# Self-attention's q, k and v projections as three products of rounded halves

**Trace summary.** The page is one execution under the profiler, slowest core; times in us unless marked ns, Lnnn a source line. Parts: engine busy times, 40 slices in busy tenths (PEclk is TensorE's granted clock), DMA queues, the critical chain, the costliest instruction groups (busy, mean ns, idle before and its releaser), DMA issues.

```text
span 1706.6 us, 36660 instructions
## 1 busy us (share of the span) xinstructions
PE 1579.7 (93%) x12007; PEld 1266.2 (74%) x12007; DVE 999.6 (59%) x2345; ACT 921.6 (54%) x2422; POOL 946.2 (55%) x1018
## 2 busy tenths in 40 slices
PE   5999999999999999999999999988661999999996
PEld 4777777777777777777777777765431999999996
DVE  4455667667666666767667666665433555555542
ACT  3554656556565555656556465553221666666652
POOL 3455555565555546555565555554113677777764
PEclk9999999999999999999999999998655999999998
DMA  4102212123121222212123121222204344444332
GB/s 122 66 22 85 85 42 88 48 72 105 38 83 41 87 70 68 87 41 86 47 72 101 42 79 35 82 67 66 81 21 143 86 98 98 103 99 96 50 45 26
DMA packets 131872, 122.44 MB, mean 72 GB/s; under 512 B 32832, under 2 KB 122816, under 8 KB 131776
## 3 DMA queue, kind: packets, MB, share of 16 engines
q1 hardware_dynamic: 115392, 104.33, 19.9%
q0 software_dynamic: 16384, 16.86, 6.0%
HBM read 69.89 MB, written 42.60 MB: 66 GB/s over the span
## 4 chain that ended last, share of the span: by engine, by line
PE 80%; DVE 8%; issue 4%; ACT 3%; DMA 2%; POOL 1%; SPq 1%; DVEq 0%; POOLq 0%; ACTq 0%
PE dense L353 8%; PE dense L354 7%; PE dense L355 7%; PE scores L429 7%; PE dense L554 7%; PE attn_out L510 6%; PE dense L361 5%; PE scoresT L473 4%; PE attn_out L528 3%; PE scoresT L490 3%; DVE self_neg_max L1214 3%; PE attn_out L353 3%; PE attn_out L354 3%; PE attn_out L355 3%; PE scores L448 2%
## 5 line engine op out<-in xcount | busy, mean ns | idle before, releaser
L1667 POOL TENSOR_SCALAR P_rows<-P_rows,rcx 128x256 f32<-128x256 f32 x512 | 466.2, 927 | 243.1 <-DVE rcx L1222 242.6
L900 ACT ACTIVATE P_rows<-scores,neg_max 128x256 f32<-128x256 f32 x512 | 235.9, 473 | 92.4 <-DVE neg_max L1206 92.4
L1206 DVE TENSOR_REDUCE neg_max<-scores 128x2 f32<-128x512 f32 x256 | 165.0, 687 | 114.5 <-PE scores L429 114.4
L1214 DVE TENSOR_REDUCE self_neg_max<-scores 128x2 f32<-128x512 f32 x256 | 164.2, 684 | 78.5 <-PE scores L448 78.1
L924 ACT ACTIVATE PT<-scoresT 128x512 f32<-128x512 f32 x256 | 139.1, 598 | 54.4 <-PE scoresT L490 53.1
L1538 DVE TENSOR_TENSOR Hl<-hid,Hh 128x512 fp32r<-128x512 f32 x128 | 86.0, 693 | 137.9 <-ACT Hh L1082 137.9
L909 ACT ACTIVATE PT<-scoresT 128x512 f32<-128x512 f32 x128 | 77.2, 603 | 162.9 <-PE scoresT L473 162.9
L1736 POOL DMA_INDIRECT out_rows<-ys,idx x64 | 113.5, 1773 | 48.3 <-DVE ys L1554 30.3
L429 PE MATMUL scores<-KT,QT 64*128 64x256 f32 x1024 | 137.0, 385 | 3.5 <-DVE self_neg_max L1214 1.4
L510 PE MATMUL attn_out<-PT,Vx 128*64 128x256 f32 x1024 | 139.6, 394 | 0.0
L473 PE MATMUL scoresT<-ident,P_rows 128*128 128x128 f32 x1024 | 136.5, 276 | 0.1
(11 more groups left out here) (246 smaller groups left out, 4346.0 us busy)
## 6 DMA issues: line engine op xcount, KB each, us to landing
self_q<-self_q_rows SPq DMA_DIRECT2D x128, 96.0 KB, 2.6
self_k<-self_k_rows SPq DMA_DIRECT2D x128, 96.0 KB, 2.5
self_q_rows<-q_parts_hi SPq DMA_DIRECT2D x64, 128.0 KB
self_k_rows<-k_parts_hi SPq DMA_DIRECT2D x64, 128.0 KB
w1s<-in_L_ffn_w SPq DMA_DIRECT2D x8, 1024.0 KB, 5.3
w2s<-in_L_ffn_w SPq DMA_DIRECT2D x8, 1024.0 KB, 8.0
xt<-in_x SPq DMA_DIRECT2D x16, 256.0 KB, 3.4
ct<-in_ctx SPq DMA_DIRECT2D x16, 256.0 KB, 2.6
```

Source lines behind the costliest of these rows:

```text
L900: last = act.activation(PN[:, r, s, q, :], bank(Sn[s])[:, q, :], ACT.Exp, bias=nm[:, q, h:h + 1], accum_out=den[:, r, 2 * s + q:2 * s + q ...
L1206: dve.tensor_reduce(nm[:, :, 2 * t + s], bank(Sn[s]), AX_X, ALU.max, negate=True)\
L1214: dve.tensor_reduce(nmy[:, :, HT * (t // 4) + 4 * s + t % 4], bank(Sn[s]), AX_X, ALU.max, negate=True).then_inc(scores_free[s], 1)
L1667: last = pool.tensor_scalar(PN[:, t % 2, s, q, :], PN[:, t % 2, s, q, :], rcx[:, t % 2, 2 * s + q:2 * s + q + 1], None, ALU.mult)
```

**Starting point.**

| what | before |
|---|---|
| time, median of 3 | 1708.84 us |
| the profiled execution's own time | 1708.31 us |
| its span in the trace | 1706.6 us |
| TensorE busy | 1579.7 us (93%) |
| VectorE busy | 999.6 us (59%) |
| ScalarE busy | 921.6 us (54%) |
| GpSimd busy | 946.2 us (55%) |
| chain that ended last: TensorE, VectorE, ScalarE | 80%, 8%, 3% |
| mean granted TensorE clock | 0.957 |

**Computes.**

```
h = layer_norm(x)                                  # (16, 256, 256)
h = layer_norm(h, ln1_g, ln1_b)                    # gain and bias per feature
q = ((h @ wq + bq) * 16 ** -0.5).reshape(b, s, 16, 16)
k = (h @ wk + bk).reshape(b, s, 16, 16)
v = (h @ wv + bv).reshape(b, s, 16, 16)
p = softmax(einsum("bqhd,bkhd->bhqk", q, k))
o = einsum("bhqk,bkhd->bqhd", p, v) @ wo + bo
```

**Modification.** The input `tf` and the weights of the three projections are held as pairs of halves. For each batch VectorE copies `tf` into a rounded high half and subtracts it for the low half (`norm_split`), between two steps that it had before; TensorE's jobs multiply high by high, low by high and high by low. The weights land in buffers that the loop uses later, and ScalarE and VectorE split them once, at the end of the first iteration. The output projection (`swo`) stays plain fp32.

```diff
--- before.py
+++ after.py
@@ -99,7 +99,9 @@
 
         Wqs, Wks, Wvs = (pair(n, [P, KD, H * HD]) for n in ("Wq", "Wk", "Wv"))
         Wos = sa("Wo", [P, HT, D])
-        swqs, swks, swvs, swos = (sa(n, [P, KD, D]) for n in ("swq", "swk", "swv", "swo"))
+        swos = sa("swo", [P, KD, D])
+        swqs, swks, swvs = (pair(n, [P, KD, D]) for n in ("swq", "swk", "swv"))
+        nT = pair("norm_T", [P, KD, S])
         QT, KT = sa("QT", [P, HT, S]), sa("KT", [P, HT, S])
         Vx = sa("Vx", [P, TT, H, HD])
         ZC = sa("inputs_T", [P, 8, S], F32R)
@@ -183,7 +185,8 @@
 
         ld_w = [sem(f"ld_wt{k}") for k in range(3)]
         ld_qkb, ld_small, ld_x, ld_c, ld_r = sem("ld_qkb"), sem("ld_small"), sem("ld_x"), sem("ld_c"), sem("ld_r")
-        w_hi, w_lo = sem("w_hi"), sem("w_lo")
+        w_hi, w_lo, sw_hi, sw_lo = sem("w_hi"), sem("w_lo"), sem("sw_hi"), sem("sw_lo")
+        norm_hi, norm_halves = sem("norm_hi"), sem("norm_halves")
         pool_consts, pool_rest = sem("pool_consts"), sem("pool_rest")
         zeroed = [sem("table0_zeroed"), sem("table1_spare")]
         spare_zeroed, spare_ready = sem("spare_zeroed"), sem("spare_ready")
@@ -237,6 +240,7 @@
             ((wide(pt_flat), by_row(Wv.rearrange("m h d -> m (h d)"))),
              split(wide(pt_flat), [m[:, :, :] for m in Wvs])),
         ]
+        sw_parts = [(q_parts[0], swqs), (q_parts[1], swks), (k_parts[0], swvs)]
         SMALL = 11
 
         blk = whole.enter_context(nc.Block())
@@ -353,6 +357,14 @@
             pe.matmul(outp, a(lhs[0]), b(rhs[0]), start=start, stop=False)
             pe.matmul(outp, a(lhs[1]), b(rhs[0]), start=False, stop=False)
             return pe.matmul(outp, a(lhs[0]), b(rhs[1]), start=False, stop=stop)
+
+        def project_3(pe, job, lhs, rhs):
+
+            for j in range(2):
+                for k in range(KD):
+                    last = three(pe, bank(dense(job))[:, j, :], lhs, rhs, lambda m: m[:, k, j * P:(j + 1) * P],
+                                 lambda m: m[:, k, :], k == 0, k == KD - 1)
+            last.then_inc(dense_full[dbank[job]], 1)
 
         def project_f32(pe, job, lhs, rhs):
 
@@ -568,13 +580,13 @@
                 return
             wait_dense(pe, job, i)
             if job == "P2q":
-                pe.wait_ge(*is_free("P2T", i))
+                pe.wait_ge(norm_halves, i)
                 if first(i - 1):
-                    pe.wait_ge(ld_self, 80)
+                    pe.wait_ge(sw_lo, 1)
             if job == "P2v":
-                project_f32(pe, job, tf, swvs)
+                project_3(pe, job, nT, swvs)
             else:
-                project_f32(pe, job, swqs if job == "P2q" else swks, tf)
+                project_3(pe, job, swqs if job == "P2q" else swks, nT)
 
         def pe_P3aT(pe, i):
             if not has(i - 2):
@@ -1038,6 +1050,11 @@
                 ot(i, 7)
 
                 neg_y(i, 0)
+                if first(i):
+                    act.wait_ge(ld_self, 80)
+                    for src, (h, _) in sw_parts:
+                        last = act.activation(h[:, :, :], src[:, :, :].bitcast(F32), ACT.Copy)
+                    last.then_inc(sw_hi, 1)
 
             iterations(act, body)
 
@@ -1265,6 +1282,15 @@
                 dve.wait_ge(*is_full("XOm", i))
                 dve.tensor_tensor(xb[:, :, :], bank(dense("XOm")), xb[:, :, :], ALU.add)\
                    .then_inc(dense_free[dbank["XOm"]], 1)
+
+            def norm_split(i):
+                if not has(i - 1):
+                    return
+                dve.wait_ge(*is_free("P2T", i))
+                dve.tensor_copy(nT[0][:, :, :], tf[:, :, :]).then_inc(norm_hi, 1)
+                dve.wait_ge(norm_hi, i)
+                dve.tensor_tensor(nT[1][:, :, :], tf[:, :, :], f32(nT[0][:, :, :]), ALU.subtract)\
+                   .then_inc(norm_halves, 1)
 
             def P2_lo(i, job):
                 if not has(i - 1):
@@ -1402,6 +1428,7 @@
                 y_max(i, 6)
 
                 xt_out(i, 2)
+                norm_split(i)
                 k(i, 0)
                 x_max(i, 4)
                 router(i - 3, 1)
@@ -1456,6 +1483,11 @@
                 y_max(i, 4)
                 ln2_apply(i - 2)
                 XO_add(i)
+                if first(i):
+                    dve.wait_ge(sw_hi, 1)
+                    for src, (h, low) in sw_parts:
+                        last = dve.tensor_tensor(low[:, :, :], src[:, :, :].bitcast(F32), f32(h[:, :, :]), ALU.subtract)
+                    last.then_inc(sw_lo, 1)
 
             iterations(dve, body)
 
@@ -1812,8 +1844,9 @@
             for a, ids in enumerate((no_ids, spare_ids)):
                 sp.dma_start(slot_d[a].rearrange("(p c) a -> p (c a)", p=P), ids).then_inc(zeroed[a], 16)
             sp.dma_start(out[T:T + SPARE, :].rearrange("(t p) d -> p t d", p=P), O2[:, :, :]).then_inc(spare_zeroed, 16)
-            for dst, src in ((Wos, Wo.rearrange("h d n -> (h d) n")), (swqs, swq), (swks, swk), (swvs, swv), (swos, swo)):
-                sp.dma_start(dst[:, :, :], by_row(src)).then_inc(ld_self, 16)
+            for dst, src in ((Wos[:, :, :], Wo.rearrange("h d n -> (h d) n")), (swos[:, :, :], swo),
+                             *((m[:, :, :].bitcast(F32), w) for (m, _), w in zip(sw_parts, (swq, swk, swv)))):
+                sp.dma_start(dst, by_row(src)).then_inc(ld_self, 16)
 
             def place_shifts(i, half):
                 if not has(i - 1 - half):
```

**Estimate beforehand.** TensorE was taken to set the pace, with short regular waits for VectorE. -6.4 us, plus half of 0 to 5.1 and half of 0 to 2, was put at about -3 to -4 us: 1705.0 us, range 1699 to 1711.

**Outcome.** Run time stayed within half a per cent, down by 0.37%.

The changed kernel takes 1703.31 us, the median of six runs, against 1709.04 us of the kernel before in six runs: a ratio of 0.9963 (95% interval 0.9951 to 0.9975), 5.7 us faster. Its profiled execution took 1704.28 us, with a span of 1702.5 us and a mean granted clock of 0.957, that of before.

A forecast was written before the change was run, and what follows sets the result against it.

The forecast's parts named there:

- the q job's gain is lost: Cross-attention q projection: its 0.20 us saving is lost, as TensorE stops behind it 0.41 us for self_neg_max.
- the k and v jobs' gains count: k and v projections: 0.20 us saved per job, 2 x 0.20 x 16 batches = 6.4 us gained.
- the k job's gain counts because the job comes after the wait: k projection, behind the wait for self_neg_max: its 0.20 us saving per batch counts.
- The delay by the input split: VectorE ahead of the cross maximum: rounding copy and subtraction delay the chain up to 0.32 us a batch, 5.1 in all.
- The one-time split of the weights: Splitting the weights costs VectorE three more operations once, at most 2 us.

**Why the prediction came out near the time, and which terms were off.**

The main cause of the 5.7 us: the k and v projections became shorter, and behind them TensorE meets no wait that grows, so their savings shorten every batch; the q projection became shorter too, but behind it TensorE stops for a result of VectorE, the maximum over the self-attention scores, and that saving is lost in the stop. A batch falls from 73.25 to 72.87 us. From the first to the last of the 16 transposes that need this maximum, one a batch, the changed kernel takes 1053.6 us and the kernel before 1060.3. That gains 6.7 us; 0.9 us are lost ahead of the first, so at the last the changed kernel is 5.8 us ahead (1244.40 against 1250.18 us in the traces).

- That the q job's gain is lost: right. It takes 1.63 us in place of 1.93, and the stop behind it grows from 0.41 to 0.82 us. With q alone put back to plain fp32 a batch takes 72.89 us, that of the changed kernel; with q alone rounded it takes 73.35 us, no less than before.
- That the k and v jobs' gains count: right, and the size, 0.20 us a job, was too small. It was read from a cross-attention job of the same shape, against the plain k job. Measured are 0.23 us for k with the transpose ahead of it and 0.30 us for v, (0.23 + 0.30) x 16 = 8.5 us and not 6.4. Leaving out batches that a late transfer or a faster rounding copy sets apart, a batch took 73.13 to 73.17 us with v alone put back and 72.82 to 72.84 in the changed kernel; with k put back as well it took 73.34 to 73.36.
- That the k job's gain counts because the job comes after the wait: right, and as far as the runs show only for that. With the transpose moved behind the k job the stop vanished and the batch stayed at 72.81 us, because the next step waited 1.01 us for a later VectorE copy on the same chain.
- The delay by the input split, forecast at up to 0.32 us a batch with half of it taken (2.6 us in all): too large. The split goes into idle time and pushes the chain by 0.12 to 0.13 us where the rounding copy takes 0.72 us and by nothing where it takes 0.43. The copy took over 0.6 us in 8 of 16 batches, which makes about 1 us in all. The forecast set full durations (1.38 us) against idle time (1.06 us). But VectorE's operations, when they follow at once, start before the one ahead has ended: in the changed kernel the rounding copy starts at 547.05 us, and the copy ahead of it runs from 546.45 for 0.69 us. So the stretch from that copy to the cross maximum grew only from 2.62 to 2.76 us, although the copy and the subtraction took 0.73 and 0.69 us. With the split moved behind the cross maximum (and q plain) the stop went from 0.53 back to 0.41 us.
- The one-time split of the weights, at most 2 us with half of it taken: near. VectorE does three subtractions of 0.68 us each ahead of the first copy of the second iteration. The changed kernel is 0.49 us later than the one before at the step ahead of them and 0.96 us later at the first transpose behind them, although the first batch's k and v jobs should by then have saved 0.53 us: 0.47 + 0.53 = 1.0 us. This is an estimate, since other stops differ there too (ahead of the first k job 0.83 us against 0.42).

So 8.5 - 1 - 1 = 6.5 us are accounted for, against 5.8 us in the traces at the end of the attention part and 5.7 us in the medians. Of the difference 0.49 us are the lateness that the changed kernel has already ahead of the weights' split, for a reason that no run shows. With it the terms fit up to the fourteenth of those transposes: 14 x 0.53 - 1 - 1 - 0.49 = 4.9 us, measured 5.0. At the last two, where the pipeline empties, the lead is uneven, 3.3 and then 5.8 us, and no term says why.

The nearness of the forecast is in part luck. Its own terms, -6.4 + 2.6 + 1, make -2.8 us or 1706.0; it wrote -3 to -4 us and 1705.0, and no term stands behind that extra microsecond. Measured against the -2.8 us, the gain was taken too small by 2.1 us and the delay too large by 1.6 us; the 0.8 us that lie between the account and the medians go the other way, and so the 5.7 us measured are 2.9 us more than those terms.

**What to carry to other kernels.**

Before a stage is made faster, look at what its engine waits for next: a saving ahead of a stop that another engine's chain sets only lengthens the stop, and moving the step that stops helps only if the chain ends there. Changes of half a per cent are better judged by the steady time of one loop pass than by the whole time, for a part of the kernel that nobody touched can move by more than the change is worth.

**What the runs showed of the hardware that was not expected.**

**A rounding copy at two prices.** VectorE's copy from SBUF to SBUF of the changed kernel took 0.43 us in some batches and 0.73 us in others, while GpSimd worked on SBUF all the time. In one batch of the second kind and one of the first, VectorE:

```profile
547.05 0.73 DVE L1290 CAST norm_T_hi<-affine_T 128x512 fp32r<-128x512 f32 x1
...
693.00 0.43 DVE L1290 CAST norm_T_hi<-affine_T 128x512 fp32r<-128x512 f32 x1
693.47 0.77 DVE L1292 TENSOR_TENSOR norm_T_lo<-affine_T,norm_T_hi 128x512 fp32r<-128x512 f32 x1
```

and GpSimd at those times:

```profile
546.13 1.90 POOL L1699 TENSOR_SCALAR P_rows<-P_rows,rcx 128x256 f32<-128x256 f32 x2
547.99 0.99 POOL L1689 COPY x_held<-xb 128x512 f32<-128x512 f32 x1
...
692.08 2.06 POOL L1699 TENSOR_SCALAR P_rows<-P_rows,rcx 128x256 f32<-128x256 f32 x2
694.10 0.61 POOL L1689 COPY x_held<-xb 128x512 f32<-128x512 f32 x1
```

Where VectorE's copy is short, GpSimd's two multiplications beside it take 2.06 and not 1.90 us: beside the copy one of the two engines gives way, now this one and now that. GpSimd as a whole isn't slower there, for its next operation, the copy of x_held, takes 0.61 and not 0.99 us. The Trainium skill, page "SBUF — State Buffer", section "Who interferes with whom", says that the two engines share a pair of SBUF ports, that a VectorE copy in a two-port mode and a GpSimd operation exclude each other on it, and that the one that issues first keeps it for its whole operation. The trace agrees that the two delay each other, with 0.43 against 0.73 us on one side and 2.06 against 1.90 on the other. It doesn't show that the first one keeps the ports to its end: in both batches GpSimd's second multiplication starts 0.02 us ahead of the copy, and the slow copy ends at 547.78 us, inside that multiplication (547.03 to 548.03). No run here changed the order on purpose.

**A stop in a part that nobody touched.** With one or two of the three projections put back to plain fp32, the time behind the last transpose for the self-attention maximum, most of it the experts' stage, was 2 to 9 us longer than in the changed kernel. With q plain, TensorE started the eighteenth of the 32 expert steps, the first of the second pass through the expert loop, with two waits of 2.58 and 2.56 us that no engine or transfer ended:

```profile
1498.13 0.65 PE L693 MATMUL scoresT<-ident,Xg 128*128 128x128 f32 x4 [2.58 <-issue]
...
1501.35 0.58 PE L358 MATMUL scoresT<-XTh,W1h 128*128 128x256 f32 x1 [2.56 <-issue]
```

The steps around it come every 11.55 us, these two took 14.29 and 16.96 us, 8.2 us more. The granted clock stood at 0.50, the 1.2 GHz level, from 1500 to 1505 us, from the second wait on, which adds to the loss. The instruction queue moves more there too. From 1487 to 1590 us, most of that second pass, it brought ten packets with q plain and none in the changed kernel. Over the whole run its packets and megabytes, with q plain and then in the changed kernel:

```profile
q8 instruction: 66, 1.08, 0.3%
```

```profile
q8 instruction: 57, 0.93, 0.2%
```

The Trainium skill, page "Runtime: NRT & Kernel Launch", section "Instruction fetch mechanics", says that a taken branch whose target isn't in the window already fetched makes the engine wait for a transfer of that code. The nine more packets and the place of the stop agree; that the stop is this wait is not shown by a run of its own. The kernels with 12135 matmuls (q plain, v plain) lose 7 to 9 us there, that with 12071 (only q rounded) about 2 to 4, those with 12007 and 12199 (before and changed) none, and which length of program falls badly was not tried by itself.
